# A graph network with an LSTM in its middle: the order of the LSTM's steps, where the stages after it begin, and how its attention gets its score terms

## The diff under test

Five things change together. (1) The LSTM's steps come in another order. (2) When the next step is at position 0, ScalarE does its gates g and i ahead of the present step's tanh, and VectorE its cell ahead of the present step's output. (3) The late stages of groups 0 to 2, up to the first graph convolution for groups 0 and 1, are placed between the last nine steps; in these steps the gates use only one of the two sets of banks, and the early stages' buffers lie over the LSTM weights of passes 1 to 3. (4) In the attention the weight matrix gets two more columns, so that the values' matmul also gives both score terms; four transposes of a broadcast column replace the score matmuls, VectorE adds term and mask tile by tile, and the division by the sum moves into the last addition. GpSimd's two attention stages go, the pipeline is one group shorter at its end, and the values are kept in three slots. (5) The LSTM weights' load starts after half of the groups of L0's last stage.

The diff, cut to its core:

```diff
 STEP_ORDER = """
-1A0.0 1A1.0 1A2.0 1A3.0 2A0.0 1A4.0 2A0.1 2A1.0 1A5.0 2A1.1 1A6.0 2A2.0 1A7.0 2A2.1 2A3.0 1B0.0 2A3.1
-3A0.0 1B1.0 3A1.0 3A0.1 1B2.0 3A1.1 2B0.0 3A0.2 1B3.0 3A2.0 3A1.2 2B0.1 1B4.0 3A2.1 4A0.0 2B1.0 3A2.2
-1B5.0 4A0.1 2B1.1 4A1.0 1B6.0 4A0.2 2B2.0 4A1.1 1B7.0 4A0.3 2B2.1 2B3.0 4A1.2 3B0.0 2B3.1 4A1.3
-3B1.0 3B0.1 3B1.1 3B2.0 3B0.2 3B1.2 3B2.1 4B0.0 3B2.2 4B0.1 4B1.0 4B0.2 4B1.1 4B0.3 4B1.2 4B1.3
+1A0.0 1A1.0 1A3.0 1A2.0 1A4.0 2A0.0 1A5.0 2A1.0 2A0.1 1B2.0 2A2.0 2A1.1 3A0.0 2A2.1 1B1.0 1B0.0 1A7.0 3A0.1
+2B0.0 1B3.0 1A6.0 3A0.2 2B1.0 1B5.0 2B0.1 2A3.0 3A1.0 1B6.0 2B1.1 2A3.1 1B4.0 3A1.1 1B7.0 3A2.0 2B2.0 3B0.0
+3A2.1 4A0.0 3A1.2 3A2.2 2B2.1 4A0.1 3B0.1 2B3.0 4A1.0 4A0.2 4A1.1 2B3.1 3B0.2 3B1.0 4A1.2 4A0.3 4B0.0 3B2.0
+4A1.3 3B1.1 3B2.1 3B1.2 3B2.2 4B0.1 4B1.0 4B0.2 4B1.1 4B1.2 4B0.3 4B1.3
...
+AHEAD = [n > 0 and j == 0 for n, (_, j, _, _) in enumerate(STEPS)] + [False]
+LAST_OF = [max(n for n, step in enumerate(STEPS) if step[2] == half) for half in range(HALVES)]
...
+LATE_PE = ((0, "back"), (1, "l2_turn"), (2, "neigh2"), (4, "scores"), (1, "neigh1"), (5, "turn_probs"),
+           (2, "conv2"), (5, "attend"), (3, "l3_turn"), (1, "conv1"), (3, "values"))
+LATE_ACT = ((1, "neigh1"), (0, "l2_norm"), (3, "l3_ht"), (1, "conv1"), (4, "exponent"), (0, "l2_ht"),
+            (1, "neigh2"), (4, "probs_t"), (2, "l3_norm"))
+LATE_DVE = ((4, "values"), (0, "back"), (0, "stats_in"), (4, "scores"), (5, "inverse_sum"), (4, "row_max"),
+            (2, "conv2"), (2, "stats"), (5, "result"))
+LATE_POOL = ((3, "add_half"), (0, "gather"), (4, "l3_params"), (1, "l2_params"))
+EARLY_PE = {(-9, 'end'): (('back', 0),), (-5, 'mid'): (('back', 1),), (-5, 'end'): (('l2_turn', 0),), (-4, 'end'):
+    (('neigh1', 0),), (-3, 'mid'): (('l2_turn', 1), ('back', 2),), (-1, 'end'): (('conv1', 0), ('neigh1', 1),
+    ('l2_turn', 2), ('conv1', 1),)}
+EARLY_ACT = {(-8, 'end'): (('l2_norm', 0),), (-5, 'mid'): (('l2_norm', 1), ('l2_ht', 0),), (-2, 'mid'): (('neigh1', 0),
+    ('l2_ht', 1),), (-2, 'end'): (('l2_norm', 2),), (-1, 'end'): (('conv1', 0), ('neigh1', 1), ('l2_ht', 2),
+    ('conv1', 1),)}
+EARLY_DVE = {(-9, 'end'): (('back', 0), ('stats_in', 0),), (-7, 'end'): (('back', 1), ('stats_in', 1),), (-4, 'end'):
+    (('back', 2),), (-3, 'mid'): (('stats_in', 2),)}
+EARLY_POOL = (("gather", 0), ("gather", 1), ("l2_params", 0), ("add_half", 0), ("gather", 2), ("l2_params", 1),
+              ("add_half", 1), ("l2_params", 2), ("add_half", 2))
+BANK = {"back": 0, "l3_turn": 0, "neigh1": 2, "values": 2, "conv1": 4, "l2_turn": 6, "turn_probs": 6, "neigh2": 3,
+        "conv2": 5, "scores": 1, "attend": 7}
+TAIL = len(STEPS) - 9
+def bank_set(n):
+    return n % 2 if n < TAIL else 1
+def bank_before(n):
+    return max((m for m in range(n) if bank_set(m) == bank_set(n)), default=-1)
...
-LATE_PE = ((0, "back"), (1, "l2_turn"), (2, "neigh2"), (4, "scores"), (1, "neigh1"), (6, "turn_probs"),
-           (2, "conv2"), (6, "attend"), (3, "l3_turn"), (1, "conv1"), (4, "values"))
-LATE_ACT = ((1, "neigh1"), (0, "l2_norm"), (3, "l3_ht"), (1, "conv1"), (4, "exponent"), (0, "l2_ht"),
-            (1, "neigh2"), (5, "probs_t"), (2, "l3_norm"))
-LATE_DVE = ((5, "values"), (0, "back"), (0, "stats_in"), (4, "scores"), (5, "inverse_sum"), (4, "row_max"),
-            (2, "conv2"), (2, "stats"), (6, "result"), (3, "s1"))
-LATE_POOL = ((3, "add_half"), (0, "gather"), (4, "l3_params"), (1, "l2_params"), (4, "s1_terms"), (6, "divide"))
-BANK = {"back": 0, "l3_turn": 0, "l2_turn": 1, "turn_probs": 1, "neigh1": 2, "values": 2, "neigh2": 3,
-        "conv1": 4, "conv2": 5, "scores": 6, "attend": 7}
+    return max((FORGETS[m] + 1 for m in range(n) if bank_set(m) == bank_set(n) and STEPS[m][1] > 0), default=0)
+LAST_EVEN = max(n for n in range(len(STEPS)) if bank_set(n) == 0)
...
+            early = sb("early", [P, 6, 2, GC], scope=zone)
+        w = sb("w", [P, PASSES, 2, 8, P], F32R)
+        w_hi, w_lo = w[:, :, 0], w[:, :, 1]
...
-            sp.wait_ge(s("l0c_z"), NG)
+            sp.wait_ge(s("l0c_z"), NG // 2)
...
-            return PS[:, 2 * gate + n % 2, 0:width(p)]
+            return PS[:, 2 * gate + bank_set(n), 0:width(p)]
...
             def gather(g, par):
+                pool.wait_ge(s("h_ready"), LAST_OF[g * HALVES // NG] + 1)
                 past(pool, s("l1b_t"), g - 1)
-                dst = late[:, GATHERED, par, :].rearrange("p (b t) -> p t b", t=T)
+                dst = early[:, GATHERED, par, :].rearrange("p (b t) -> p t b", t=T)
...
-            def divide(g, par):
-                pool.wait_ge(s("l3_rinv"), g + 1)
-                past(pool, s("l3_t2"), g - 1)
-                r = small[:, par, 3, :].unsqueeze(2).broadcast_to([P, GT, P])
-                nc.gpsimd.tensor_tensor(tiles(late[:, L3_PN, par, :]), tiles(late[:, L3_P, par, :]), r,
-                                        ALU.mult).then_inc(s("l3_pn"), 1)
-            def s1_terms(g, par):
-                pool.wait_ge(s("l3_h"), g + 1)
-                past(pool, s("l3_s1"), g - 1)
-                nc.gpsimd.tensor_tensor(tiles(late[:, L3_TERMS, par, :]), tiles(late[:, L3_H, par, :]),
-                                        repeated(wa1_row[:], GT), ALU.mult).then_inc(s("l3_terms"), 1)
...
+            gate_order = ((GATE_G, "g", ACT.Tanh), (GATE_I, "i", ACT.Sigmoid), (GATE_F, "f", ACT.Sigmoid),
+                          (GATE_O, "o", ACT.Sigmoid))
+            for n, (p, j, half, u) in enumerate(STEPS):
+                w, par = width(p), n % 2
+                gates_out(n, gate_order[2:] if AHEAD[n] else gate_order)
+                for name, g in EARLY_ACT.get((n - len(STEPS), "mid"), ()):
+                    stages[name](g, g % 2)
+                if AHEAD[n + 1]:
+                    gates_out(n + 1, gate_order[:2])
                 act.wait_ge(s("c_ready"), n + 1)
                 c = cell[:, state(p, half, u), 0:w] if p > 1 else ig[:, par, 0:w]
                 nc.scalar.activation(gates[:, par, 4, 0:w], c, ACT.Tanh).then_inc(s("tc_done"), 1)
...
             def scores(g, par):
 
                 dve.wait_ge(s("l3_s"), g + 1)
-                dve.wait_ge(s("l3_s1"), g + 1)
-                s1 = small[:, par, 0, :].unsqueeze(2).broadcast_to([P, GT, P])
-                nc.vector.tensor_tensor(tiles(late[:, L3_Z, par, :]), tiles(PS[:, BANK["scores"], :]), s1,
-                                        ALU.add).then_inc(s("l3_z"), 1)
+                for i in range(GT):
+                    last = nc.vector.scalar_tensor_tensor(tile(late[:, L3_Z, par, :], i), tile(PS[:, BANK["scores"], :], i),
+                                                          wh[:, g % WH_SLOTS, i, P:P + 1], mask[:], ALU.add, ALU.add)
+                last.then_inc(s("l3_z"), 1)
...
-                nc.vector.tensor_copy(late[:, L3_WH, par, :], PS[:, BANK["values"], :]).then_inc(s("l3_we"), 1)
+                past(dve, s("l3_att"), g + 1 - WH_SLOTS)
+                b = BANK["values"]
+                nc.vector.tensor_copy(wh[:, g % WH_SLOTS].rearrange("p (k i) c -> p k (i c)", k=2),
+                                      PS[:, b:b + 2, 0:2 * (P + 2)]).then_inc(s("l3_we"), 1)
...
-                nc.vector.tensor_tensor(group(X, g), PS[:, BANK["attend"], :], group(X, g), ALU.add).then_inc(s("l3_x"), 1)
+                dve.wait_ge(s("l3_rinv"), g + 1)
+                for i in range(GT):
+                    x_tile = X[:, bass.ds((g * GT + i) * P, P)]
+                    last = nc.vector.scalar_tensor_tensor(x_tile, tile(PS[:, BANK["attend"], :], i), small[:, par, 3, i:i + 1],
+                                                          x_tile, ALU.mult, ALU.add)
+                last.then_inc(s("l3_x"), 1)
...
+            for n, (p, j, half, u) in enumerate(STEPS):
+                w, par = width(p), n % 2
+                gate_o, tanh_c = (gates[:, par, k, 0:w] for k in (GATE_O, 4))
+                if not AHEAD[n]:
+                    cell_state(n)
+                for name, g in EARLY_DVE.get((n - len(STEPS), "mid"), ()):
+                    stages[name](g, g % 2)
+                if AHEAD[n + 1]:
+                    cell_state(n + 1)
+                dve.wait_ge(s("o_done"), n + 1)
+                dve.wait_ge(s("tc_done"), n + 1)
+                nc.vector.tensor_tensor(tanh_c, gate_o, tanh_c, ALU.mult).then_inc(s("hf_done"), 1)
...
+            def l3_values(g, par):
+                pe.wait_ge(s("l3_e"), g + 1)
+                past(pe, s("l3_we"), g)
+                past(pe, s("l2_n1e"), taken("values", "neigh1", g))
+                past(pe, s("l2_n2e"), taken("values", "neigh2", g))
+                for i in range(GT):
+                    half, k = i // 2, i % 2
+                    last = mm(PS[:, BANK["values"] + half, k * (P + 2):(k + 1) * (P + 2)], tile(late[:, L3_HT, par, :], i),
+                              w3x[:], start=k == 0, stop=k == 1, skip_group_check=True)
+                last.then_inc(s("l3_w"), 1)
+            def l3_scores(g, par):
```

(147 more changed lines are left out.)

128 lines of the change are left out of this document (27 added, 101 removed).

## What the kernel has to compute

```python
def _lstm_last(Wih, Whh, bih, bhh, xs):
    def step(carry, x_t):
        h, c = carry
        g = x_t @ Wih.T + h @ Whh.T + bias
        i, f, gg, o = jnp.split(g, 4, axis=-1)
        c = sigmoid(f) * c + sigmoid(i) * jnp.tanh(gg)
        h = sigmoid(o) * jnp.tanh(c)
...
def _L1_gnn_ref(x, adj, ...):
    h = relu(einsum('ts,bsh->bth', adj, x @ Wg0 + bg0))
    h = relu(einsum('ts,bsh->bth', adj, h @ Wg1 + bg1))
    for p in range(1, 5):            # windows of p tokens
        last = _lstm_last(Wih[p-1], Whh[p-1], ..., windows of h)
        h = h.at[:, last token of each window, :].set(last)
    return h
def _L2_gnn_ref(x, adj, ...):
    h = relu(x @ w1_loop + adj @ (x @ w1_neigh) + b1)
    h = relu(h @ w2_loop + adj @ (h @ w2_neigh) + b2)
    return (x + h) * 0.5
def _L3_gnn_ref(h, adj_matrix, W, a):
    Wh = h @ W
    s1, s2 = Wh @ a1, Wh @ a2
    e = s1[:, :, None] + s2[:, None, :]
    e = where(e >= 0, e, 0.2 * e); e = where(adj_matrix == 0, -inf, e)
    return softmax(e, axis=-1) @ Wh
def reference(...):
    x = x + L0(relu(layernorm(x)))
    x = x + L1(relu(layernorm(x)))
    x = x + L2(relu(layernorm(x)))
    x = x + L3(relu(layernorm(x)))
```

## Where the time went without the edit

| what | value |
|---|---|
| time, median of 3 runs | 632.01 us (631.63 to 632.22) |
| time of the profiled execution | 630.43 us |
| its span | 628.6 us |
| TensorE busy (PE) | 561.3 us, 89% |
| VectorE busy (DVE) | 449.1 us, 71% |
| ScalarE busy (ACT) | 441.5 us, 70% |
| GpSimd busy (POOL) | 199.1 us, 32% |
| granted TensorE clock, mean | 0.967 |

### One profiled run, no edit

The page is one execution under the profiler, slowest core; times in us unless marked ns, Lnnn a source line. Parts: engine busy times, 40 slices in busy tenths (PEclk is TensorE's granted clock), DMA queues, the critical chain, the costliest instruction groups (busy, mean ns, idle before and its releaser), DMA issues.

```text
span 628.6 us, 9598 instructions
## 1 busy us (share of the span) xinstructions
PE 561.3 (89%) x2970; PEld 440.6 (70%) x2970; DVE 449.1 (71%) x1172; ACT 441.5 (70%) x922; POOL 199.1 (32%) x339
## 2 busy tenths in 40 slices
PE   3999596799988988989999999998399999999995
PEld 2544233588876767878878889786277888888874
DVE  4674676699757777777777787776438777777674
ACT  4999484799957667666666666665168878787764
POOL 4552000544470000000000000000548778787663
PEclk9999798799999999989999999999689999999999
DMA  7300000000300000000000000000000000000001
GB/s 240 101 2 1 1 1 0 1 1 2 134 2 1 0 2 1 1 0 2 0 1 1 1 2 0 1 0 2 0 1 0 19 18 35 19 35 18 35 35 67
DMA packets 5696, 12.21 MB, mean 19 GB/s; under 512 B 1040, under 2 KB 1296, under 8 KB 5520
## 3 DMA queue, kind: packets, MB, share of 16 engines
q1 hardware_dynamic: 4752, 10.49, 4.7%
q10 hardware_dynamic: 896, 1.14, 0.6%
HBM read 7.43 MB, written 4.19 MB: 18 GB/s over the span
## 4 chain that ended last, share of the span: by engine, by line
PE 39%; DVE 26%; ACT 15%; issue 10%; POOL 7%; DMA 1%; DVEq 0%; POOLq 0%; ACTq 0%
PE PS L753 15%; DVE gates L681 6%; ACT gates L465 6%; PE PS L795 5%; PE PS L760 4%; ACT st L281 3%; DVE cell L678 3%; ACT Y L403 3%; DVE ig L673 3%; PE PS L850 3%; DVE cell L675 3%; PE PS L859 2%; DVE h_hi L683 2%; POOL norm L308 2%; PE PS L823 2%
## 5 line engine op out<-in xcount | busy, mean ns | idle before, releaser
L461 ACT ACTIVATE gates<-PS,gate_bias 128x512 f32<-128x512 f32 (+1 forms) x230 | 138.2, 667 | 9.5 <-PE PS L859 6.6
L351 POOL TENSOR_TENSOR late<-h_hi,h_lo 128x512 f32<-128x512 f32 x16 | 20.4, 1280 | 259.1 <-DVE h_lo L685 259.1
L850 PE MATMUL PS<-h_hi,w_hi 128*128 128x512 f32 (+1 forms) x230 | 89.6, 390 | 8.2 <-ACT gates L461 5.7
L850 PE MATMUL PS<-h_lo,w_hi 128*128 128x512 f32 (+1 forms) x230 | 88.6, 385 | 0.0
L850 PE MATMUL PS<-h_hi,w_lo 128*128 128x512 f32 (+1 forms) x230 | 88.5, 385 | 0.0
L681 DVE TENSOR_TENSOR gates<-gates 128x512 f32<-128x512 f32 (+1 forms) x66 | 44.5, 674 | 49.7 <-ACT gates L465 49.7
L465 ACT ACTIVATE gates<-cell 128x512 f32<-128x512 f32 (+1 forms) x50 | 30.6, 612 | 64.0 <-DVE cell L678 48.2
L308 POOL TENSOR_TENSOR norm<-var_eps,half_neg 128x4 f32<-128x4 f32 x64 | 66.2, 1034 | 21.9 <-ACT st L281 14.6
L753 PE MATMUL PS<-mats,late 128*128 128x128 f32 x512 | 68.0, 279 | 1.1 <-ACT late L397 1.1
L753 PEld LDWEIGHTS PS<-mats,late 128*128 128x128 f32 x512 | 63.6, 194 | 6.9 <-issue 3.6
L397 ACT COPY late<-PS 128x512 f32<-128x512 f32 x80 | 45.5, 575 | 31.0 <-PE PS L760 27.3
(11 more groups left out here) (129 smaller groups left out, 1135.0 us busy)
## 6 DMA issues: line engine op xcount, KB each, us to landing
X<-in_x SPq DMA_DIRECT2D x16, 256.0 KB, 4.0
out<-X SPq DMA_DIRECT2D x16, 256.0 KB, 2.0
raw_w<-in_lstm SPq DMA_DIRECT2D x1, 2048.0 KB, 8.2
mats<-in_mats ACTq DMA_DIRECT2D x1, 768.0 KB, 8.8
rows<-in_rows ACTq DMA_DIRECT2D x1, 192.0 KB, 6.7
mats<-in_mats ACTq DMA_DIRECT2D x1, 64.0 KB, 3.3
A<-in_adj ACTq DMA_DIRECT2D x2, 16.0 KB, 3.8
AT<-in_adjt ACTq DMA_DIRECT2D x2, 16.0 KB, 3.8
```

The costliest lines, as they stand in the source:

```text
L461: nc.scalar.activation(gates[:, par, gate, 0:w], bank(gate, n, p), func, bias=gate_bias[:, col:col + 1]).then_inc(s(name + "_done"), 1)
L850: last = mm(bank(gate, n, p), wt[:, p - 1, gate, :], windows((h_hi, h_lo)[part], p, j, half, u), start=k == 0, stop=k == 2 and j == 0)
```

## Timing with the edit

The edit saved 4.6% of the run time.

The changed kernel takes 601.36 us (median of 4 runs, 601.07 to 602.23) against 631.99 us before. The ratio of its times to those of before is 0.9536, with a 95% interval of 0.9513 to 0.956. The span of the profiled execution fell from 628.6 to 598.9 us.

What follows compares the result with a forecast made beforehand. The prediction took TensorE to bound the late groups and most of the LSTM, with idle time at the seam and the LSTM's start. Its terms summed as 632 - 10 - 13 + 2 - 8 - 4 = 599 us, range 585 to 612.

Steps and rivals of the forecast that it cites:

- Gates ahead of the tanh: LSTM's start: taking the 0.64 us tanh out of about 14 position-0 rounds, with heavier steps mixed in sooner, saves 8 us.
- The new order: LSTM's start: heavier steps mixed in sooner, counted within the 8 us together with the tanh taken out of the round.
- The seam: From 425 to 460 us: three groups started among the last nine steps save 13 us; the single bank set costs about 2.
- The scores: Late groups' attention: new scores save 0.64 us of TensorE in each of 16 groups, 10 us in all.
- VectorE's work: Late groups: VectorE loses a sum and gains six smaller instructions, about even, staying below 9.4 us a group.
- The shorter end: Pipeline's end: one round less to drain gives some 4 us more, an estimate, part of it already in the 10 us.
- The weight load: Ahead of the LSTM: loading its weights earlier saves nothing.
- The way to the other side: Reordered LSTM: in-order queues stall, 66 steps each lose about 0.6 us, 40 us in all, giving 639 us; chance slower 0.03.

## Review

### Why the prediction was right, and which steps were wrong

The prediction was 599 us with a range of 585 to 612 us, and 601.36 us was measured. That the time came out so close is in part luck. The attention (10 us in the rounds and 4 us at the end) was overrated by about 14 us and the LSTM underrated by about 9 us, and the small terms made up the rest.

**The main cause.** The kernel is faster because TensorE no longer stands idle in the LSTM and behind it. Two parts bring nearly all of it. The gates ahead of the tanh, with the new order, took the LSTM from 261.4 to 244.3 us where no late stage lay inside it. The late stages inside the LSTM lengthened it to 249.4 us, and cut the time from its last hidden state to the first group's second convolution, the seam, from 20.9 to 3.8 us (20.1 us before the change). With the late stages taken back alone the kernel took 614.13 us against 601.36. With the gates ahead taken back alone it took 624.88 us, more than they bring by themselves, as the new order without them is worse than the old one. With the gates ahead and the new attention, but the old order and no late stage inside the LSTM, it took 619.38 us, a ratio of 0.9836 to the kernel before; the new attention alone gave no gain.

**Gates ahead of the tanh: right mechanism, size too small.** The prediction took the tanh of 0.64 us out of about 14 rounds early in the LSTM, with heavier steps mixed in sooner, 8 us for both, and said that the rest of the LSTM is bound by TensorE and stays. The failed step is the term of 8 us together with that last sentence. In the kernel before, VectorE waited for the tanh in all 66 steps, 49.7 us in all. With the gates ahead, in the old order, it waited 9.7 us in 13 steps, but longer for the gates themselves: all its waits for ScalarE fell from 56.8 to 45.6 us. The LSTM took 251.0 us, 10.4 us less, while the new attention alone left it at 261.4 us; the shorter LSTM started at a mean clock of 0.83, which hides an estimated 1.7 us more. The round of a position-0 step went from 3.25 to 2.75 us. The room for a gain could have been read beforehand: TensorE's idle time over the whole LSTM was 19.6 us, and only 8.7 us of it lay in the first stretch. Another 4.8 us lay between 250 and 400 us and 6.1 us behind 425 us, small holes in stretches that looked full. With gates ahead and new order, but no late stages inside it, the LSTM takes 244.3 us, 17.1 us less: 13.1 us of idle time are gone, all 4.8 us between 250 and 400 us among them. The other 4.0 us are busy time of TensorE, for the same 1074 matmuls. About 1.7 us of these, an estimate, are a short fall of the clock that only the kernel before has (0.78 from 270 to 275 us and 0.88 from 275 to 280); what the rest is stays open.

The Trainium skill, "Perfetto Trace Analysis", section "Tensor Engine Instruction (MATMUL, LD_WEIGHTS)", states that ScalarE, VectorE and GpSimd take their instructions strictly in order. This kernel shows what that costs: the tanh waits for VectorE's cell, and the next step's gates, whose banks TensorE had already filled, stood behind it. In the LSTM ScalarE's tanh waited for VectorE for 77.2 us before and for 31.4 us in the changed kernel.

**The new order: taken as part of the 8 us, and it helps only together with the gates ahead.** With the old order in the changed kernel the LSTM took 253.8 us, so the order is worth 4.4 us. Without the gates ahead, the new order made an LSTM of 273.3 us, worse than the old order's 261.4 us, with TensorE waiting 20.7 us for ScalarE to free banks. So the worth of the parts cannot be added up: taking back order, gates ahead and early stages one at a time costs 4.6, 23.5 and 12.8 us, 40.9 in all, where the change brought 30.6.

**The seam: right in its net, with both terms too small.** Forecast were 13 us saved, as about 8 us of late matmuls fill TensorE's holes, less 2 us for the single set of banks, 11 us net. With the late stages moved back behind the LSTM the kernel took 614.13 us, so they are worth 12.8 us. The trace splits it: 17.1 us at the seam (20.9 against 3.8 us), less 5.1 us by which the LSTM grows. The late matmuls were sized right, as TensorE's busy time in the LSTM grows by 8.1 us with them. But only 3.0 us of that went into holes (idle time 6.6 us without them, 3.6 us with them), and the other 5.1 us made the LSTM longer. What part of the remaining idle time the single set of banks causes was not tried. GpSimd's two attention stages were not the cause of the long seam: with them gone and the late groups starting behind the LSTM, it stayed at 20.1 to 21.1 us.

**The scores: wrong.** The step that failed is "The new scores should save 0.64 us of TensorE in each group, 16 x 0.64 = 10 us in all". The 0.64 us were there on the engine, 1.08 against 0.44 us. But a group fell only from 10.11 to 9.72 us, and only nine of the 15 rounds were of that length, 3.5 us in all. The first reason is that the values, 130 columns wide for each tile, now need a second bank, which they share with the second neighbour product. That product waits for the values' copy, and about 0.24 us of a full round are given back. With the values kept in one bank, and their two score terms left out, the group took 9.48 us and the 15 rounds 3.7 us less. The second is the filling and emptying of the pipeline: put into the kernel before alone, the new attention made the six shorter rounds 1.7 us longer together and the end 2.5 us longer, and gave 631.42 us against 630.52, a ratio of 1.001 (0.9994 to 1.0026), no gain at all. VectorE's work was not about even, as the prediction had it: it rose from 7.7 to 8.6 us a group, which stays below the 9.72 us of a round.

**The shorter end: wrong in sign.** Four us less were forecast for one round less to drain, and the end grew from 22.1 to 24.4 us. A shorter lag does not shorten an end in which one group goes from engine to engine. There the scores had been independent of the values and now wait for them and their copy (1.95 us from the start of the values to the start of the scores in the last group), and the last eight matmuls ran at half clock (0.50), 2.09 us instead of 1.17.

**The weight load** was forecast to bring nothing. The LSTM starts 1.5 us earlier in the changed kernel, at 180.9 us instead of 182.4, and 0.2 us earlier with the new attention alone; the other variants of the changed kernel start at 180.9 to 181.8 us. What of this is the earlier load was not tried.

**The way to the other side** (each of 66 steps losing 0.6 us in queues, 639 us) did not come about. A stall of this kind is real all the same: without the gates ahead, the LSTM took 11.9 us longer in the new order than before the change.

### What to carry to other kernels

Where engines take their work in order, put what is ready (the next step's gates) ahead of what still waits for another engine (this step's tanh), and choose the order of the steps again afterwards, since an order is only good for the length of round that it was made for. Take the room for such a change from the bottleneck engine's idle time over the whole stage, not from the slice where it is easiest to see. Work moved into a full stage makes that stage longer, except for the part that finds a hole. A product that becomes cheaper on the bottleneck engine is worth only what is left after its new waits: look at which banks it now shares, and at the fill and the drain, where the length of the dependent chain counts and not the busy time.

### What the runs showed of the hardware

- Sharing a bank cost TensorE 0.24 us in a full round although the copy it waited for was over before the matmuls ahead of it had ended: VectorE's copy ran from 512.57 to 513.27 us, and the matmuls to 513.40 us. But the next weight load was due when the last of these matmuls started, at 513.13 us, before the copy's end. It came at 513.38 us, after a gap of 0.22 us.
- Four smaller operations cost VectorE more than one large one: the four of 128 columns that read PSUM and add term and mask took 1.12 us together, where the one addition over 512 columns that they replace, which reads PSUM too, takes 0.69 us. In the full rounds this stayed off the path, as VectorE was busy for 44.36 of 50 us. In the last group they lie in the chain that ends the kernel.
- A transposed tile of float32 cost TensorE half of a product of the same size: four took 0.44 us, and the four products of a stage, eight matmuls in the trace, 0.89 us.
- At the seam of the kernel before TensorE was busy for 2.2 of the 10 us from 440 to 450 us, and its clock was 0.50 from 450 to 460 us, where eight matmuls took 2.09 us instead of 0.89. With late work inside the LSTM the clock stayed at 1.00 there.
